# Causal mask products of an attention kernel: row halves of TensorE's array replaced by quarters

## The edit

The order of the two loops is swapped, and each mask product loads only the 64 columns of the identity half that are not zero and writes only the 64 partitions of PSUM that belong to them. There are as many products as before, of the same length; no two of the four of a pair write the same place, so each is the last for its place (`stop=True`). What waits for them is signalled at the same points, or, for the first head of the second pass, after the second product in place of the third.

```diff
                     if masked:
-                        for x in range(2):
-                            for e in range(2):
-                                rows = slice(64 * e, 64 * e + 64)
-                                ins = pe.matmul(ps[:, at + e, keys - P:keys], half_bf[rows, x, 0:P],
-                                                half_bf[rows, x, P:2 * P], start=False, stop=(x == 1))
+                        for e in range(2):
+                            for x in range(2):
+                                rows, cols = slice(64 * e, 64 * e + 64), slice(64 * x, 64 * x + 64)
+                                ins = pe.matmul(ps[cols, at + e, keys - P:keys], half_bf[rows, x, cols],
+                                                half_bf[rows, x, P:2 * P], start=False, stop=True)
                     ins.then_inc(filled, 1)
...
-                    for x in range(2 if blocks else 0):
-                        for e in range(2):
-                            rows = slice(64 * e, 64 * e + 64)
-                            ins = pe.matmul(ps[:, second_bank(L, n, s, 2 * pair + e), 0:P * blocks],
-                                            half_bf[rows, x, 0:P], half_bf[rows, x, 2 * P:(2 + blocks) * P],
-                                            start=False, stop=(x == 1), skip_group_check=True)
-                            if x == 1:
-                                ins.then_inc(second, 1)
+                    for e in range(2 if blocks else 0):
+                        for x in range(2):
+                            rows, cols = slice(64 * e, 64 * e + 64), slice(64 * x, 64 * x + 64)
+                            ins = pe.matmul(ps[cols, second_bank(L, n, s, 2 * pair + e), 0:P * blocks],
+                                            half_bf[rows, x, cols], half_bf[rows, x, 2 * P:(2 + blocks) * P],
+                                            start=False, stop=True, skip_group_check=True)
+                        ins.then_inc(second, 1)
```

## What the kernel has to compute

```python
scores = jnp.einsum('bhqd,bhkd->bhqk', q, k) * scale
causal = jnp.tril(jnp.ones((t, t), dtype=bool))
scores = jnp.where(causal[None, None], scores, -jnp.inf)
att = jax.nn.softmax(scores, axis=-1)
y = jnp.einsum('bhqk,bhkd->bhqd', att, v)
```

## The kernel as it stood

| | |
|---|---|
| device time, median of 3 (lowest, highest) | 899.7 us (897.73, 900.29) |
| the profiled execution: its time, its span | 899.99 us, 898.2 us |
| mean granted TensorE clock | 0.904 |
| PE, DVE, ACT busy over the span | 727.8, 703.6, 575.3 us |
| first attention's steady part, 180 to 230 us: PE, DVE, ACT busy of 50 us | 45.76, 41.67, 35.44 us |
| granted clock there | 1.00 |
| mask products of the first pass (L1334): count, busy | 512, 37.3 us |
| mask products of the second pass (L1362): count, busy | 384, 30.6 us |
| chain that ended last, over the span | DVE 52%, PE 29%, ACT 7%, POOL 6% |

### Profiler output for the unedited kernel

One profiled execution on the slowest core, in us unless ns is written; L12 is line 12 of the kernel. 1 busy time (PEld: TensorE's weight loads), 2 busy tenths in 40 slices (PEclk: granted clock), 3 DMA queues, 4 the chain that ended last, 5 costly groups with the idle time before them and its releaser, 6 DMA issues.

```text
span 898.2 us, 17669 instructions
## 1 busy us (share of the span) xinstructions
PE 727.8 (81%) x7091; PEld 288.0 (32%) x7097; DVE 703.6 (78%) x1221; ACT 575.3 (64%) x1111; POOL 137.6 (15%) x290
## 2 busy tenths in 40 slices
PE   4675899899999885878575999999999999984474
PEld 4332344333433342433320122222222222323364
DVE  7568877797779545777679999999999999764556
ACT  1231677767776656666430799899999889894131
POOL 5132000000000224232310000000000000113402
PEclk9975899999999997989775799999999999998568
DMA  9490011011100000000830010101011000000001
GB/s 282 136 274 32 4 38 40 3 38 38 39 4 3 3 1 1 0 1 31 216 129 13 2 29 12 39 1 38 3 38 37 3 4 3 3 1 1 1 1 47
DMA packets 25549, 35.67 MB, mean 40 GB/s; under 512 B 5705, under 2 KB 12580, under 8 KB 25124
## 3 DMA queue, kind: packets, MB, share of 16 engines
q1 hardware_dynamic: 25468, 34.55, 13.8%
HBM read 20.52 MB, written 14.02 MB: 38 GB/s over the span
## 4 chain that ended last, share of the span: by engine, by line
DVE 52%; PE 29%; ACT 7%; POOL 6%; issue 4%; DMA 1%; SPq 0%; POOLq 0%; ACTq 0%; another core or an unknown queue 0%; DVEq 0%
DVE nmax L1027 24%; DVE nmax_far L1027 19%; PE ps L1381 6%; PE ps L1353 4%; PE ps L1328 3%; ACT probs L774 3%; PE ps L1298 2%; POOL rstd L531 1%; PE ps L1405 1%; PE ps L1362 1%; DVE bn L924 1%; PE ps L1592 1%; DMA OS<-masks_in 1%; PE ps L1625 1%; PE ps L1452 1%
## 5 line engine op out<-in xcount | busy, mean ns | idle before, releaser
L774 ACT ACTIVATE probs<-ps 128x512 f32<-128x512 f32 (+1 forms) x832 | 437.7, 579 | 146.3 <-PE ps L1353 85.1
L1027 DVE TENSOR_REDUCE nmax<-ps 128x2 f32<-128x1024 f32 (+3 forms) x256 | 283.6, 1119 | 38.7 <-PE ps L1334 21.8
L1381 PE MATMUL ps<-probs,Vx 128*9 128x256 f32 x3328 | 249.5, 375 | 5.5 <-ACT OS L763 3.8
L1027 DVE TENSOR_REDUCE nmax_far<-ps 128x2 f32<-128x1024 f32 (+2 forms) x192 | 207.5, 1081 | 1.2 <-PE ps L1328 1.2
L1328 PE MATMUL ps<-TK,TQ 48*128 48x512 bf16 (+3 forms) x896 | 169.9, 384 | 45.3 <-DVE nmax L1027 24.3
L1353 PE MATMUL ps<-TQ,TK 51*128 51x512 bf16 (+3 forms) x896 | 161.4, 368 | 8.0 <-ACT probs L774 3.8
L1353 PEld LDWEIGHTS ps<-TQ,TK 51*128 51x128 bf16 x896 | 41.3, 93 | 162.8 <-ACT probs L774 144.5
L1381 PEld LDWEIGHTS ps<-probs,Vx 128*9 128x9 f32 x3328 | 51.4, 88 | 124.3 <-issue 65.0
L573 POOL TENSOR_TENSOR nmax<-nmax,zeros 128x16 bf16<-128x16 f32 x32 | 7.0, 220 | 494.6 <-DVE nmax L1033 427.2
L1328 PEld LDWEIGHTS ps<-TK,TQ 48*128 48x128 bf16 x896 | 44.5, 95 | 99.0 <-DVE nmax L1027 46.3
L1334 PE MATMUL ps<-half_bf 64*128 64x128 bf16 x512 | 37.3, 230 | 0.0
(11 more groups left out here) (225 smaller groups left out, 782.7 us busy)
## 6 DMA issues: line engine op xcount, KB each, us to landing
stack<-arena SPq DMA_DIRECT2D x8, 768.0 KB, 3.9
TQ<-stack SPq DMA_DIRECT2D x32, 192.0 KB, 3.6
TK<-stack SPq DMA_DIRECT2D x32, 192.0 KB, 4.4
stack<-arena SPq DMA_DIRECT2D x8, 512.0 KB, 4.2
stack<-arena SPq DMA_DIRECT2D x8, 256.0 KB, 3.0
arena<-down_in SPq DMA_DIRECT2D x1, 1536.0 KB, 6.3
X<-x_in SPq DMA_DIRECT2D x2, 512.0 KB, 4.9
TMP<-rope_in SPq DMA_DIRECT2D x1, 1024.0 KB, 9.2
```

The source lines that it names most:

```text
L774: act.activation(probs[:, s % 2, j, 0:width], ps[:, second_bank(L, n, s, j), 0:width], ACT.Exp, scale=SCALE).then_inc(exps, 1)
L1027: dve.tensor_reduce((nmax, nmax_far)[half][:, par, qt // 4, :, col], ps[:, at:at + 2, 0:plan.keys(jj)], AX.X, ALU.max, negate=True)\
L1381: ins = pe.matmul(ps[32 * j:32 * j + VW, VALUE_BANK, q0:q1], Vx[:, n, kt, j, :], probs[:, s % 2, j, off:off + q1 - q0], start=(first and p ...
```

## Timing with the edit

Slower: a run takes 2.0% more time than it did.

| | before | after |
|---|---|---|
| device time, median (lowest, highest) | 899.67 us (897.73, 900.29) | 917.04 us (915.03, 918.4) |
| ratio, 95% interval | | 1.0195 [1.017, 1.022] |
| profiled span, mean granted clock | 898.2 us, 0.904 | 914.6 us, 0.899 |
| mask products, first pass: busy, one | 37.3 us, 230 ns | 33.6 us, 253 ns |
| mask products, second pass: busy, one | 30.6 us, 237 ns | 26.2 us, 263 ns |

The kernel became 17.4 us slower, though the busy time of the mask products fell. The period is the distance from one transpose of row maxima to the same transpose of the next head group on the chain: 205.23 to 234.67 us before, 183.17 to 214.30 us after. It repeats to 0.02 us through the steady part, at a granted clock of 1.00 in both kernels, so the 1.69 us that it grew by are not the clock's.

A forecast was written before the change was run, and what follows sets the result against it. TensorE was taken to bound over a third of each attention period, VectorE's row maxima mostly the rest; 1.5 us lost over 8 periods, about 12 us, plus about 2 us from slack, gave 913 us, range 903 to 924.

The forecast's parts named there:

- changing shape costs 0.09 to 0.13 us: First attention, TensorE: every quarter mask group gets an empty entry gap of 0.09 to 0.13 us after scores of another shape.
- four quarters take one round: First attention's mask groups: four quarter products run at once, one round in place of two, 0.055 us less per group.
- masks followed by values have no exit gap: About 7 of 14 mask groups precede value products, where the gap behind masks exists already; the other 7 get a new one.
- The sum: Per period, in the stretch TensorE bounds: 14 x 0.1 + 7 x 0.12 - 14 x 0.055 = 1.5 us lost.
- The rest of the period: The other half of the mask groups, mostly behind VectorE's row maxima, meets slack, partly used up: about 2 us more in all.
- The count of periods: First attention: 8 periods, one per group of heads, at 1.5 us each, about 12 us lost.
- The way to a faster kernel: First attention: switching two 64-row shapes costs nothing and quarters overlap, 6 to 8 us gained, 893 us; chance of faster 0.18.

## Afterwards

### Why the prediction was right, and where its terms were off

The forecast was slower, 913 us, with 903 to 924 as its range; measured were 917.04 us, 1.0195 times the 899.67 us before, interval [1.017, 1.022]. The mechanism held; two sizes in its sum were off and cancelled, and the granted clock, which was not in the forecast, added some us.

**The main cause.** The masks stand between products of another shape, 64 rows by 128 columns, and each switch of TensorE between that shape and quarters leaves it empty for about 0.1 us, longer than the 0.05 us of streaming that four quarters at once save. With quarters for the scores as well, so that scores and masks have one shape, the same quarter masks took 0.06 us of the chain in place of 0.18, and the kernel took 893.68 us, beside 898.41 for the kernel before, in place of 917.04. Going back to row halves for the masks of one pass gave back about half: 907.04 us with those of the second pass alone in quarters, and 906.13 us with those of the first alone.

**The step "changing shape costs 0.09 to 0.13 us".** It was read from switches that the kernel had already, from masks to value products and from these to scores. It held at the new place: from scores of 384 columns to masks 0.26 us from start to start, in place of 0.17. The page "TensorEngine Tiling (Array Packing)" of the Trainium skill, Key Properties, says that a change of tiling mode, and not only of tile, drains the engine; the traces agree, with that 0.09 us and with loads that begin no earlier than the products behind a switch (masks' load and first mask product both at 220.35 us; before, the load ran 0.16 ahead). Whether the empty time is the drain itself or the load that cannot begin until it is over was not separated.

**The step "four quarters take one round".** It held: in the changed kernel four ended 0.25 us after the first start, one alone taking 0.24. With scores in quarters the masks fell from 0.11 us in row halves to 0.06, the 0.055 us that had been reckoned. For the second pass's masks of 256 columns it is twice that, 0.22 to 0.11 us, and the sum had 0.055 for every group.

**The step "masks followed by values have no exit gap".** It held in kind and was mis-sized. Start to start it went from 0.20 to 0.18 us, a saving of 0.02 where 0.055 was expected. A group followed by values so costs 0.09 - 0.02 = 0.07 us in place of 0.045. A group of 128 columns followed by scores costs 0.09 + 0.08 = 0.17, as expected (0.10 + 0.12 - 0.055); one of 256 columns costs 0.11, less than expected.

**The sum.** A period is the distance from a transpose of row maxima to the same one of the next head group. For its stretch that TensorE bounds, 14 groups of masks on the chain, 1.5 us had been added up: it grew from 9.84 to 11.31 us, by 1.47. The hit has some luck in it, since the groups before values cost more than reckoned and those of 256 columns less. The rest of the period, where VectorE's row maxima bound most, grew by 0.22 us, and about 0.25 had been allowed (2 us over 8 groups); so the period grew by 31.13 - 29.44 = 1.69 us. Over a whole period the mask products hold 12.8% of the chain after, 4.0 us, in place of 6.6%, 1.9 us, and the row maxima 27.4%, 8.5 us, in place of 40.9%, 12.0 us.

**The count of periods.** At the gate products near the attention's end the loss stood at 337.0 - 322.2 = 14.8 us, against a forecast of 14 (8 periods and 2 us more). That it came so near is luck too, as it was not made of eight equal parts: 0.3 us came before the first transposes of row maxima, 3.5 in the first period, 10.2 in six more at 1.69 each, and 0.8 behind them. In the first period the clock took part: in 95 to 100 us it was granted 1.00 before and 0.50 after.

**The step that was not in the forecast: the granted clock.** Nothing was put down for it, and the three profiles of kernels with more switches show it lower in two places. In the first period some 1.8 us of the 3.5 are above what a later period lost. The two kernels with quarter masks in one pass lost more there as well, 1.95 and 2.98 us against 0.69 and 0.95 in a later period, and were granted 0.61 (first pass changed) and 0.50 (second) in 95 to 100 us; the one with only the order swapped was granted 1.00 and lost nothing, and the one all in quarters had 0.85 and lost nothing either. Behind the attention, from the end of the gate products to ScalarE's first normalisation, it took 15.2 us in place of 12.0, at 0.50 in 342 to 347 us and 0.61 in 347 to 352, where the answering stretch before had 1.00. Both kernels with quarter masks in one pass had a like fall (0.50 in 332 to 337 us with the first pass changed, 0.50 in 335 to 340 with the second); the one with the order alone and the one all in quarters were granted 1.00 up to 337 and 335 us. So both came in each of the three profiles with more switches and in none of the others, with one profile of each kernel. What brings them about was not tested. Of the 3.2 us at the hand-over 1.6 came back further on: the profiled spans differ by 914.6 - 898.2 = 16.4 us.

**The rivals.** The way to a faster kernel, that switching between two shapes with 64 rows is free, fell with the 0.26 us from scores to masks in place of 0.17. That the swapped loops do the harm fell too: with them alone, in row halves, the kernel took 898.56 us beside 898.41. That quarter weights cannot be loaded behind other products fell with the kernel all in quarters, whose mask loads began 0.2 us ahead of their products.

**What stays open.** With scores and masks all in quarters the kernel gained 4.7 us, ratio 0.9955 [0.9935, 0.9974]. Seven periods, 0.39 us shorter each in the steady part, make 2.7 of them. In its profile 1.6 us had been lost ahead of them, and another 3.2 were gained between the two attentions, where the clock differed: it was granted 0.95 in 420 to 440 us and the kernel before 0.86. The kernel with only the order swapped had 0.94 there, so that part is not shown to be the quarters' doing. The 0.39 is itself less than 14 x 0.05 = 0.7 us: on the chain the score products in quarters took a little more than in row halves (0.34 against 0.33 us, 0.41 against 0.39), and in each period one pair of scores waited for VectorE to hand back its bank, 0.23 us from masks to scores (210.26 to 210.49) for 0.06 of streaming.

### What to carry to other kernels

Price a smaller tile of the array by its neighbours, not by itself: if the products before and behind it have another shape, each switch costs about 0.1 us, which the saving on 128 columns (0.05 us) cannot pay for, and that on 256 columns (0.11 us) pays for one switch of two. The price can be read beforehand, from the distance between starts wherever the kernel switches shape already. If the smaller tile is wanted, give the neighbours the same shape, here with the scores cut in quarters too (893.68 us), or group all products of one shape together, which was not tried here.

### What the runs showed that was not expected

- Twice the number of score products in quarters, four at once, kept nearly the pace of two row halves: 0.41 us against 0.39 for 512 columns, with loads of 0.12 us for four against 0.10 for two.
- The order of the four row-half products, alternating halves or not, makes no difference on the chain: 0.11 us for the four in both.
- A switch of shape also switches off the loads' running ahead: the loads' idle time before those of the first pass's masks, with nothing to wait for, went from 2.1 to 18.8 us in all.
- In the profiles with more switches TensorE was granted the lower clock for longer at the attention's start (until about 102 us in place of 95) and again for some 10 us at the hand-over behind it, and the two stretches took about 5 us more than the switches alone account for, of which 1.6 came back later. Why was not tested.
